# Rows of the feed-forward's first stage rounded two pairs ahead, and gathered rows of layer 1 scaled by ScalarE and added by GpSimd

**Profiler page.** One profiled execution on the slowest core, in us unless ns is written; L12 is line 12 of the kernel. 1 busy time (PEld: TensorE's weight loads), 2 busy tenths in 40 slices (PEclk: granted clock), 3 DMA queues, 4 the chain that ended last, 5 costly groups with the idle time before them and its releaser, 6 DMA issues. The chain is left out here.

```text
span 3031.8 us, 57744 instructions
## 1 busy us (share of the span) xinstructions
PE 2660.3 (88%) x20806; PEld 1987.7 (66%) x20807; DVE 2117.7 (70%) x3938; ACT 1772.7 (58%) x2891; POOL 659.4 (22%) x663
## 2 busy tenths in 40 slices
PE   8999889998796999999699999778999888567799
PEld 6777654444695888888577877645555555333587
DVE  5666648888343331111389999779999999867799
ACT  3333358777232222222266666479999999767786
POOL 0111103445375000100332321031222221200000
PEclk9999999999797999999899999889999999889899
DMA  4000162222676444444411110011111111034676
GB/s 133 1 1 1 31 229 85 75 85 64 242 264 216 142 144 144 141 142 142 138 46 41 37 41 22 4 41 26 27 28 29 30 29 29 3 153 194 221 230 202
DMA packets 135667, 291.85 MB, mean 96 GB/s; under 512 B 21520, under 2 KB 58384, under 8 KB 130832
## 3 DMA queue, kind: packets, MB, share of 16 engines
q1 hardware_dynamic: 117648, 237.39, 24.2%
q0 software_dynamic: 17792, 51.40, 5.2%
HBM read 184.90 MB, written 103.81 MB: 95 GB/s over the span
## 5 line engine op out<-in xcount | busy, mean ns | idle before, releaser
L1294 ACT ACTIVATE cx_h<-bank,c_b 128x256 f32<-128x256 f32 (+1 forms) x288 | 117.6, 459 | 388.4 <-PE bank L1246 388.4
L1951 DVE TENSOR_SCALAR e_low<-bank 128x2048 f32<-128x2048 f32 x128 | 293.3, 2291 | 28.4 <-PE bank L1844 28.4
L1246 PE MATMUL bank<-cx_zT,cx_w 128*128 128x256 f32 (+1 forms) x1152 | 250.1, 371 | 2.1 <-DMA cx_w<-cw_dram 1.2
L1826 ACT ACTIVATE e_low<-e_low 128x2048 f32<-128x2048 f32 x128 | 244.7, 1911 | 4.1
L1257 PE MATMUL bank<-c_w,cx_h 128*128 x1088 | 246.6, 379 | 0.0
L1824 ACT ACTIVATE e_low<-e_low 128x2048 f32<-128x2048 f32 x128 | 243.6, 1903 | 0.0
L1246 PEld LDWEIGHTS bank<-cx_zT,cx_w 128*128 128x128 f32 x1152 | 212.1, 192 | 30.3 <-DMA cx_w<-cw_dram 1.6
L1257 PEld LDWEIGHTS bank<-c_w,cx_h 128*128 128x128 f32 x1088 | 201.2, 190 | 24.4
L1844 PE MATMUL bank<-e_qT,e_kT 32*128 32x256 f32 x2048 | 147.2, 400 | 68.5 <-DVE e_high L1952 67.7
L1309 DVE COPY cx_zT<-bank 128x512 f32<-128x512 f32 (+1 forms) x72 | 47.7, 662 | 202.5 <-PE bank L1237 202.5
L1317 DVE TENSOR_TENSOR cx_y<-bank,c_b 128x512 f32<-128x512 f32 (+1 forms) x72 | 47.6, 661 | 199.0 <-PE bank L1257 199.0
(11 more groups left out here) (386 smaller groups left out, 6585.7 us busy)
## 6 DMA issues: line engine op xcount, KB each, us to landing
cx_w<-cw_dram SPq DMA_DIRECT2D x72, 512.0 KB, 3.6
hidden<-fu_h SPq DMA_DIRECT2D x32, 1024.0 KB, 3.8
fd_h<-hidden SPq DMA_DIRECT2D x64, 512.0 KB, 4.1
cx_rows<-expert_rows SPq DMA_DIRECT2D x64, 256.0 KB, 3.5
slot_y<-cx_y POOLq DMA_DIRECT2D x64, 256.0 KB, 2.6
g_cT<-ctxT_dram SPq DMA_DIRECT2D x32, 256.0 KB, 5.0
queries<-g_qT SPq DMA_DIRECT2D x32, 256.0 KB, 5.5
b_qT<-queries SPq DMA_DIRECT2D x32, 256.0 KB, 2.7
```

The source lines that it names most:

```text
L1246: last = nc.tensor.matmul(H[k][f // 2][:, (f % 2) * GROUP_ROWS:(f % 2) * GROUP_ROWS + cols], w1[k][:, c, f * P:(f + 1) * P], zT[k][:, c, 0 ...
L1826: nc.scalar.activation(flat(low[n % RING][:]), flat(low[n % RING][:]), ACT.Exp, scale=-1.0).then_inc(low_ready, 1)
L1951: nc.vector.tensor_scalar(flat(low[n % RING][:]), HEADS4.rearrange("p r s -> p (r s)"), -1.0, 0.0, ALU.mult, ALU.max).then_inc(neg_ready, 1)
```

**Old kernel.**

| | before |
|---|---|
| time, median of 3 | 3037.41 us (3037.13 to 3038.9) |
| profiled execution, its own time | 3033.9 us |
| its span in the trace | 3031.8 us |
| busy: TensorE / VectorE / ScalarE / GpSimd | 88% / 70% / 58% / 22% of the span |
| gathers of layer 1 (L1469) | 1485.4 to 1854.4 us |
| rounding of the first feed-forward stage (L2252) | 2661.0 to 2818.8 us |

**Computes.**

```python
# end of layer 0: mixture of experts, 2 of 8 experts per token
x = x + moe(layernorm(x))      # sum over the 2 chosen experts of prob * y
# layer 1, first block: RWKV
h = layernorm(x)
shifted = concat([0, h[:, :-1]])
k, v, r = mix(h, shifted, time_mix_*) @ W*.T      # r through a sigmoid
x = x + (r * wkv(k, v, decay, first)) @ Wo.T      # wkv: a stable scan over the tokens
# layer 1, last block: feed-forward with quantised activations and weights
def quantize_a16(x):
    scale = 32767 / max(abs(x))          # over the whole tensor
    return clip(round(x * scale), -32768, 32767) / scale
hidden = gelu(quantize_a16(layernorm(x)) @ W_in_sim + b_in)      # 256 -> 1024
x = x + quantize_a16(hidden) @ W_out_sim + b_out
```

**Modification.** In the RWKV block, from batch 4 on, ScalarE multiplies the gathered rows by their probabilities in place (weigh, one instruction per tile and expert), GpSimd adds both experts' rows to X, one add of two tiles for each expert (collect in GpSimd's block), and VectorE only takes the statistics (statistics). The first four batches are done as before. The gathered tiles of both token tiles become one buffer. The order of VectorE's and ScalarE's steps in the loop also changes. In the first feed-forward stage the rounded rows have two sets of buffers, the rows of pair n + 2 are rounded between the two maxima of pair n, and two pairs are rounded before the loop.

```diff
@@ -1425,7 +1425,7 @@
         wo, cols = sb("wo", [P, DC, D]), sb("cols", [P, 5, DC])
         rest, wcol, limit, neg_limit = sb("rest", [P, 3, DC]), sb("wcol", [P, DC]), sb("limit", [P, DC]), sb("neg_limit", [P, DC])
         shift, decay = sb("shift", [P, NT]), sb("decay", [P, DC, S])
-        chosen_y = [[[sb(f"chosen{k}{c}{n}", [P, D]) for n in range(TB)] for c in range(CHOSEN)] for k in range(RING)]
+        chosen_y = [[sb(f"chosen{k}{c}", [P, TB, D]) for c in range(CHOSEN)] for k in range(RING)]
         spread, moments, log_var, rstd = sb("spread", [P, NT, 6]), sb("moments", [P, NT, 2]), sb("log_var", [P, NT]), sb("rstd", [P, NT])
         z = [sb(f"z{k}", [P, TB, D]) for k in TWO]
         zT = [sb(f"zT{k}", [P, DC, S + 1]) for k in TWO]
@@ -1438,9 +1438,9 @@
         nd, whole = sb("nd", [P, 2, DC, S]), sb("whole", [P, DC, S])
         gate, y = sb("gate", [P, DC, S]), [sb(f"y{k}", [P, DC, S]) for k in TWO]
...
         chosen_in = [sem(f"chosen_in{k}") for k in range(RING)]
         K, V, R, T = bank[0:2], bank[2:4], bank[4:7], bank[7]
         halves = lambda b: b[:].rearrange("p (c s) -> p c s", c=DC)
@@ -1461,13 +1461,26 @@
                 nc.gpsimd.memset(zT[k][:, :, 0:1], 0.0).then_inc(setup, 1)
                 nc.gpsimd.memset(pp[k][:, :, 0:1], -1e30).then_inc(setup, 1)
                 nc.gpsimd.memset(ex[k][:, 0, :, :, 0:1], 0.0).then_inc(setup, 1)
+
+            def collect(b):
+                x = t["X"][:, b * TB:(b + 1) * TB, :]
+                pool.wait_ge(weighed, CHOSEN * TB * (b - AHEAD + 1))
+                nc.gpsimd.tensor_tensor(x, x, chosen_y[b % RING][0][:], ALU.add).then_inc(pool_first, 1)
+                pool.wait_ge(pool_first, b - AHEAD + 1)
+                nc.gpsimd.tensor_tensor(x, x, chosen_y[b % RING][1][:], ALU.add).then_inc(pool_second, 1)
+
             for b in range(B):
-                if b >= RING:
+                if b >= AHEAD + RING:
+                    pool.wait_ge(pool_second, b - RING - AHEAD + 1)
+                elif b >= RING:
                     pool.wait_ge(second_in, TB * (b - RING + 1))
                 for c in range(CHOSEN):
                     for n in range(TB):
-                        pool.indirect_dma_start(chosen_y[b % RING][c][n][:], None, t["slot_y"],
+                        pool.indirect_dma_start(chosen_y[b % RING][c][:, n, :], None, t["slot_y"],
                                                 bass.IndirectOffsetOnAxis(ap=t["slot"][:, c, b * TB + n:b * TB + n + 1], axis=0)).then_inc(chosen_in[b % RING], 16)
+                if b > AHEAD:
+                    collect(b - 1)
+            collect(B - 1)
 
         @block.scalar
         def _(act):
@@ -1481,6 +1494,13 @@
                 nc.scalar.activation(log_var[:, own], moments[:, own, 1], ACT.Ln, bias=t["eps"][:]).then_inc(log_var_ready, 1)
                 act.wait_ge(log_var_ready, b + 1)
                 nc.scalar.activation(rstd[:, own], log_var[:, own], ACT.Exp, scale=-0.5).then_inc(rstd_ready, 1)
+
+            def weigh(b):
+                act.wait_ge(chosen_in[b % RING], 16 * CHOSEN * TB * (b // RING + 1))
+                for c in range(CHOSEN):
+                    for n in range(TB):
+                        y, tile = chosen_y[b % RING][c][:, n, :], b * TB + n
+                        nc.scalar.activation(y, y, ACT.Copy, scale=t["prob"][:, c, tile:tile + 1]).then_inc(weighed, 1)
 
             def normalise(b):
                 act.wait_ge(shift_ready, b + 1)
@@ -1539,22 +1559,25 @@
                     turned(b - 2)
                     normalise(b)
             turned(1)
+            weigh(AHEAD)
             for b in range(B + 1):
                 if known(b):
                     receptance(b)
                     exponents(b)
-                if known(b + AHEAD):
-                    root(b + AHEAD)
                 if known(b):
                     exponentials(b)
                 if known(b - 1):
                     logarithm(b - 1)
+                if known(b + AHEAD):
+                    root(b + AHEAD)
                 if known(b + AHEAD - 1):
                     normalise(b + AHEAD - 1)
                 if known(b + 2):
                     turned(b + 2)
                 if known(b - 1):
                     gates(b - 1)
+                if known(b + AHEAD + 1):
+                    weigh(b + AHEAD + 1)
 
         @block.tensor
         def _(pe):
@@ -1670,16 +1693,22 @@
                     nc.vector.bn_stats(t["bn"][:, n, :], t["X"][:, n, :])
 
             def collect(b):
-                tiles = range(b * TB, (b + 1) * TB)
                 dve.wait_ge(chosen_in[b % RING], 16 * CHOSEN * TB * (b // RING + 1))
                 for c, done in enumerate((first_in, second_in)):
                     for n in range(TB):
                         x, tile = t["X"][:, b * TB + n, :], b * TB + n
                         if c:
                             dve.wait_ge(first_in, b * TB + n + 1)
-                        nc.vector.scalar_tensor_tensor(x, chosen_y[b % RING][c][n][:], t["prob"][:, c, tile:tile + 1], x, ALU.mult, ALU.add).then_inc(done, 1)
+                        nc.vector.scalar_tensor_tensor(x, chosen_y[b % RING][c][:, n, :], t["prob"][:, c, tile:tile + 1], x, ALU.mult, ALU.add).then_inc(done, 1)
+                statistics(b)
+
+            def statistics(b):
+                tiles = range(b * TB, (b + 1) * TB)
+                if b >= AHEAD:
+                    dve.wait_ge(pool_second, b - AHEAD + 1)
                 for n in tiles:
-                    dve.wait_ge(second_in, n + 1)
+                    if b < AHEAD:
+                        dve.wait_ge(second_in, n + 1)
                     nc.vector.bn_stats(spread[:, n, :], t["X"][:, n, :]).then_inc(spread_ready, 1)
                 for n in tiles:
                     dve.wait_ge(spread_ready, n + 1)
@@ -1715,20 +1744,20 @@
             for b in range(B + 2):
                 if known(b):
                     maxima(b)
-                if known(b + AHEAD):
-                    collect(b + AHEAD)
                 if known(b - 1):
                     ratio(b - 1)
+                if known(b + AHEAD):
+                    statistics(b + AHEAD)
                 if known(b - 2):
                     add(b - 2)
                 if known(b - 1):
                     gates(b - 1)
-                if known(b + AHEAD):
-                    centre(b + AHEAD)
                 if known(b):
                     states(b)
                 if known(b - 1):
                     weigh(b - 1)
+                if known(b + AHEAD):
+                    centre(b + AHEAD)
 
 
 def layer1_stablemax(nc, t, d, bank):
@@ -2147,8 +2176,8 @@
         sb = lambda n, shape, dt=FP: ctx.enter_context(nc.sbuf_tensor("fu_" + n, shape, dt))
         LANES, TURNS = range(PAIR), TRIPS // 2
         WIDE, HALF, RING, AHEAD = PAIR * S, FC // 2, 4, 5
-        z = [sb(f"z{p}", [P, TB, D]) for p in LANES]
-        zq = [[sb(f"z{part}{p}", [P, TB, D], BF) for p in LANES] for part in ("hi", "lo")]
+        z = [[sb(f"z{k}{p}", [P, TB, D]) for p in LANES] for k in range(2)]
+        zq = [[[sb(f"z{part}{k}{p}", [P, TB, D], BF) for p in LANES] for part in ("hi", "lo")] for k in range(2)]
         zT = [[sb(f"zT{part}{k}", [P, DC, WIDE], BF) for part in ("hi", "lo")] for k in range(2)]
         h = [sb(f"h{k}", [P, FC, WIDE]) for k in range(2)]
         peak = sb("peak", [P, 2 * TRIPS])
@@ -2208,7 +2237,7 @@
 
         @block.tensor
         def _(pe):
-            def turn(n):
+            def turn(n, j):
                 pe.wait_ge(z_ready, n * PAIR + PAIR)
                 pe.wait_ge(zT_ready, n * 2 + 2)
                 for part in range(2):
@@ -2216,7 +2245,7 @@
                         for c in range(DC):
                             for k in range(TB):
                                 last = nc.tensor.matmul(T(part)[:, p, c * S + k * P:c * S + (k + 1) * P],
-                                                        zq[part][p][:, k, c * P:(c + 1) * P], t["identb"][:], start=True, stop=True)
+                                                        zq[j][part][p][:, k, c * P:(c + 1) * P], t["identb"][:], start=True, stop=True)
                     last.then_inc(zT_raw, 1)
 
             def up(n, k, more):
@@ -2229,9 +2258,9 @@
                                                     start=c + part == 0, stop=c + part == DC)
                     last.then_inc(h_raw, 1)
                     if f == AHEAD - 1 and more:
-                        turn(n + 1)
-
-            turn(0)
+                        turn(n + 1, (k + 1) % 2)
+
+            turn(0, 0)
             with pe.Fori(0, TURNS - 1) as i:
                 for k in range(2):
                     up(i * 2 + k, k, True)
@@ -2242,33 +2271,34 @@
         def _(dve):
             nc.vector.sem_inc(peak_ready, 4)
 
-            def rounded(n):
+            def rounded(n, k):
                 for p in LANES:
-                    if not isinstance(n, int) or n:
 ```

(44 more changed lines are left out.)

**After the run.**

| | before | after |
|---|---|---|
| time, median of 3 | 3037.41 us | 2985.35 us (2982.36 to 2986.56) |
| profiled span | 3031.8 us | 2980.7 us |
| first to last weighing step of VectorE in RWKV (L1662, after L1685), 31 batches | 416.7 us | 404.6 us |
| first to last maximum of the first feed-forward stage (L2261, after L2289) | 157.8 us | 120.4 us |

A forecast was written before the change was run, and what follows sets the result against it. The prediction took VectorE as RWKV's limit, moving to TensorE, and TensorE's wait for VectorE's rounding as the feed-forward's loss; 22 us plus 24 us gave 46 us off, 2992 us, range 2974 to 3012.

The forecast's parts named there:

- 24 us for the feed-forward: First feed-forward stage: rounding rows two pairs ahead saves 1.7 us by 14 pairs, giving 24 us.
- 22 for RWKV: RWKV block: 0.8 us saved in each of the 28 batches that change, giving 22 us.
- The halves act in stretches that run one after the other, so they add.: RWKV block and first feed-forward stage: their savings add, to 46 us off.
- VectorE's late rounding leaves TensorE standing 2.4 us a pair, and the wait goes.: First feed-forward stage: TensorE's 2.4 us wait per pair for rounded rows goes with rounding two pairs ahead.
- 8.7 us a pair: First feed-forward stage: TensorE and ScalarE then bound each other near 8.7 us, as transposes and evictions interleave with products.
- VectorE is the limit, and taking 1.66 us a batch from it moves the limit to TensorE.: RWKV block: VectorE is busy 98.76 us of 100; moving four weighted adds off it makes TensorE the limit.
- should not end a wait: RWKV block: GpSimd's two adds, 2.6 us beside its gathers while VectorE does maxima and ratio, should end no wait.
- The ceiling of 1.0 us a batch: RWKV block: the most to gain is TensorE's 1.0 us wait per batch for VectorE's residual add.
- ScalarE has room for the scalings.: RWKV block: four scalings, at most 0.59 us each, raise ScalarE from some 8.8 to 11 us of about 13.
- ScalarE's chain gives back the 0.2 us a batch between the ceiling and the forecast.: RWKV block: the chain from exponentials to logarithm gives back part of the 1.0 us ceiling, leaving 0.8 us per batch.
- The way to slower, statistics standing for late adds.: RWKV block: VectorE stands 2.5 us per batch behind late adds, time about 3061 us; slower overall had chance 0.03.

**Why the prediction held, and which of its terms did not.**

The kernel went from 3037.4 to 2985.4 us. The main cause is the rounding two pairs ahead in the feed-forward's first stage: alone it takes 38 us off (2999.0 us). The offload in the RWKV block takes 12 us off alone (3024.8 us). The forecast of 2992 us held, but its closeness is in part luck: the forecast took 24 us for the feed-forward and 22 for RWKV, and of the errors of 14 us too little and 10 us too much most cancels.

**The halves act in stretches that run one after the other, so they add.** Right: 38 and 12 us alone, 52 together.

**Feed-forward: VectorE's late rounding leaves TensorE standing 2.4 us a pair, and the wait goes.** The mechanism was right. The term of 24 us was too small because the forecast let TensorE and ScalarE hold each other to 8.7 us a pair. They don't. Before, TensorE's transposes came late, and ScalarE's evictions of them with them, 10.34 us from one pair to the next:

```profile
2706.84 1.02 ACT L2184 ACTIVATE fu_zThi<-bank 128x1024 bf16<-128x1024 f32 x1 [2.22 <-PE bank L2218]
2717.18 1.02 ACT L2184 ACTIVATE fu_zThi<-bank 128x1024 bf16<-128x1024 f32 x1 [2.21 <-PE bank L2218]
```

In the timeline of after they start 7.80 us apart:

```profile
2707.14 1.01 ACT L2213 ACTIVATE fu_zThi<-bank 128x1024 bf16<-128x1024 f32 x1
2708.04 1.02 ACT L2213 ACTIVATE fu_zTlo<-bank 128x1024 bf16<-128x1024 f32 x1
2708.95 6.09 ACT L2221 ACTIVATE fu_h<-bank,f_cols 128x512 f32<-128x512 f32 x8
2714.94 1.01 ACT L2213 ACTIVATE fu_zThi<-bank 128x1024 bf16<-128x1024 f32 x1
```

ScalarE finds each transpose ready, with no idle time before it, and TensorE runs the stage without a gap (100.00 us busy of 100). 10.35 us a pair became 7.80, which is TensorE's own work: 32 products that come 0.216 us apart and 0.9 us of transposes. The mis-sized term is thus the 0.9 us a pair that the forecast took as lost between two engines, which none of its rows showed; with four PSUM banks for the products nothing was lost here. 2.55 us by 14 pairs is 35.7 of the 37.4 us by which the stage got shorter. Some 1.5 us more is one pair of before in which TensorE's clock had fallen (granted clock 0.86 over 12 us, 11.89 us for the pair) after a wait of 2.60 us; with the waits gone it stayed at 1.00. The forecast did not have this. Where in the pair the rounding stands is indifferent: placed ahead of both maxima it left the stage at 120.4 us.

**RWKV: VectorE is the limit, and taking 1.66 us a batch from it moves the limit to TensorE.** Half right. VectorE was the limit (98.76 us of 100), and its wait-maker, the residual add, did come earlier. But the forecast said of GpSimd's adds beside VectorE's work only that they should not end a wait, and did not ask whether VectorE can run beside them. Where both its inputs lay in SBUF, it did not. The shift step of 128x2 numbers took 1227 ns beside the add and 150 ns before the change, so 1.08 of the 1.66 us came back every batch, booked as busy time of VectorE. A batch went from 13.74 us only to 13.34, half of the 0.8 us forecast, and the stretch from 416.7 to 404.6 (1.7 us of this is one batch of before, in which TensorE's granted clock was 0.88 over 14 us and VectorE stood 1.7 us for ScalarE). Without the adds the stretch is 389.9 us, 26.8 below before, so without this loss the forecast's 22 us would have been reached; with GpSimd memsets of 1.38 us each in the adds' place, which only write, it is 389.9 too, and the shift step takes 154 ns. So the cost is not GpSimd's time nor a late result, it is its reading of SBUF. The ceiling of 1.0 us a batch was about right: in the best version, described below, TensorE has no gap and a batch takes 12.55 us, 1.2 less than before.

The Trainium skill, "SBUF — State Buffer", section "SBUF: two separate sides", says this beforehand: a VectorE instruction with two SBUF inputs and a GpSimd instruction that reads SBUF share a pair of ports by an exclusive lock, and the later one blocks fully. The runs agree, in both directions: the shift step waited for the add (1.23 us against 0.15), the add for the weighing step (1736 ns against 1271), and beside memsets neither waited.

**ScalarE has room for the scalings.** Right: four at 498 ns raised it from 64.43 to 78.64 us of 100. With the scalings and no adds the stretch was 389.9 us.

**ScalarE's chain gives back the 0.2 us a batch between the ceiling and the forecast.** Not in the kernel as forecast: there VectorE stood 0.5 us in 100 for ScalarE's logarithm, and what was lost was lost to the adds. The chain counts only once the adds are out of the way. With the shift step put ahead of the states, VectorE stood 0.45 us a batch for the logarithm. Putting the residual add ahead of the statistics as well released TensorE's transposes earlier, and that wait and TensorE's own went together: 383.3 us for the stretch and 2968.1 us for the kernel.

**The way to slower, statistics standing for late adds.** It did not occur: in the changed kernel the adds of a batch ended 3.8 us before VectorE came to their statistics (1700.73 and 1704.52). Even in the timeline of a version with the steps in their old order, where the statistics come ahead of the ratio, the adds had ended 0.9 us before VectorE asked for their result.

**What to carry to other kernels.**

When work moves from VectorE to GpSimd, list VectorE's instructions that run beside it. Those with two tensors in SBUF stood until a GpSimd instruction that reads SBUF had ended, even one of 128x2 numbers, and the profile shows it as a longer mean and not as a wait. So put instructions with an operand in PSUM there instead. After such an offload look again at the order within the loop: one small step moved and two others swapped were worth 17 us here (2985.4 to 2968.1 us), more than the offload as it was made (12 us). Where two engines pass work through a ring of banks and each hand-over is issued before it is needed, start from the busier engine's own time as the pace; here no surcharge on it was needed.

**What the runs showed of the hardware that was not expected.**

- A 128x2 VectorE instruction took 1.23 us beside a GpSimd add of 128x512, and 0.15 us beside a GpSimd memset of 128x1536. A 128x512 multiply took 1.70 us when the add was first, and 0.67 us when it was first itself; then the add was longer, 1.74 us against 1.27.
- Once removed from one instruction, the standing moved to the next one with two SBUF inputs (L1670, 1216 to 1560 ns): in this loop the order of the steps set how long VectorE stood for the adds.
- Scans and scalar-tensor operations with one operand in PSUM ran beside the add at their old length (two scans in 1.25 us). A scan with both operands in SBUF was met like any other: the add that began 0.5 us before its end took 1.58 us.
- Before the change, one TensorE wait for VectorE early in each stretch (2.89 and 2.60 us) was followed by the lower clock: 15.49 us for a batch instead of 13.80, and 11.89 us for a pair instead of 10.35. The later waits of 2.4 us a pair were followed by the full clock (granted clock 1.00 from 2695 to 2820 us).
